# Two cross-attention stages re-ordered: the key projection two sequences ahead, and the top-k products split

## The edit

In the 16-head stage the key projection gets banks of its own, 4 to 6 (the score banks), and is issued two sequences ahead, at the end of a sequence, in two chunks and one around the last wave. The values go between wave 3 and wave 4. The waves are spread over the whole sequence, and the last unit's sums no longer cross into the next one. VectorE reads the finished sums before wave 2 and normalises them before wave 4. In the top-k stage the averaged products are issued in two halves, with two extra matmuls (keep_clock, whose results nobody reads) after the first half and two of three score chunks between the halves. The product of the joining matrix with the reciprocals goes from VectorE to ScalarE, which does it in two multiplications.

```diff
--- before.py
+++ after.py
@@ -978,7 +978,8 @@
     GS = 4 * S
     UNITS = KT // 2
     WAVES = 8
-    MAX_BANK, S_BANK, P_BANK = 0, 3, 7
+    V_WAVE = 4
+    MAX_BANK, S_BANK, KEY_BANK, P_BANK = 0, 3, 4, 7
     SUM_AT = 256
     with ExitStack() as st:
         cxt = k.sb(st, "ctx_cols", [DA, 2, NK])
@@ -1046,17 +1047,19 @@
 
             @block.tensor
             def _(pe):
-                def keys(b, par, loaded):
-                    pe.wait_ge(ctx_in[par], loaded)
-                    if since(b, 1):
-                        pe.wait_ge(tops_read, b * WAVES)
-                    for c in range(3):
-                        mm = pe.matmul(k.bank(MAX_BANK + c, 0, K3), wkt[:, :], cxt[:, par, c * K3:(c + 1) * K3], start=True,
+                def keys(b, par, loaded, chunks):
+                    if 0 in chunks:
+                        pe.wait_ge(ctx_in[par], loaded)
+                        if since(b, 2):
+                            pe.wait_ge(exp_done, (b - 1) * UNITS)
+                    for c in chunks:
+                        mm = pe.matmul(k.bank(KEY_BANK + c, 0, K3), wkt[:, :], cxt[:, par, c * K3:(c + 1) * K3], start=True,
                                        stop=True)
-                    mm.then_inc(k_ready, 1)
+                    if 2 in chunks:
+                        mm.then_inc(k_ready, 1)
 
                 def values(b, par):
-                    pe.wait_ge(k_moved, b + 1)
+                    pe.wait_ge(tops_read, b * WAVES + V_WAVE)
                     for n in range(KT):
                         mm = pe.matmul(k.bank(MAX_BANK + n // 4, (n % 4) * D, (n % 4 + 1) * D, p1=KW),
                                        cxt[:, par, n * KW:(n + 1) * KW], wva, start=True, stop=True)
@@ -1064,8 +1067,12 @@
 
                 def tops(b, par, w):
                     if w == 0:
+                        pe.wait_ge(k_moved, b + 1)
+                        pe.wait_ge(q_masked, b + 1)
+                        if since(b, 1):
+                            pe.wait_ge(tops_read, b * WAVES)
+                    elif w == V_WAVE:
                         pe.wait_ge(v_moved, b + 1)
-                        pe.wait_ge(q_masked, b + 1)
                     else:
                         pe.wait_ge(tops_read, b * WAVES + w)
                     for i in range(3 * w, 3 * w + 3):
@@ -1087,6 +1094,8 @@
                 def scores(b, par, u):
                     if u == 0:
                         pe.wait_ge(rows_moved, b + 1)
+                        if more(b):
+                            pe.wait_ge(k_moved, b + 2)
                     else:
                         pe.wait_ge(exp_done, b * UNITS + u)
                     for j in range(2):
@@ -1114,35 +1123,53 @@
                     mm.then_inc(summed, 1)
 
                 def body(i, par, b):
-                    loaded = i * 16 + 16 if par == 0 else i * 16 + 32
-                    if since(b, 1):
-                        sums(b - 1, 1 - par, UNITS - 1)
+                    other = 1 - par
                     rows(b, par)
                     if more(b):
-                        keys(b + 1, 1 - par, loaded)
+                        tops(b + 1, other, 0)
                     scores(b, par, 0)
                     if more(b):
-                        values(b + 1, 1 - par)
+                        tops(b + 1, other, 1)
                     scores(b, par, 1)
+                    if more(b):
+                        tops(b + 1, other, 2)
                     sums(b, par, 0)
+                    scores(b, par, 2)
                     if more(b):
-                        tops(b + 1, 1 - par, 0)
-                    for u in range(2, UNITS):
-                        scores(b, par, u)
-                        if more(b):
-                            tops(b + 1, 1 - par, 2 * u - 3)
-                        sums(b, par, u - 1)
-                        if more(b) and u < UNITS - 1:
-                            tops(b + 1, 1 - par, 2 * u - 2)
+                        tops(b + 1, other, 3)
+                    sums(b, par, 1)
+                    scores(b, par, 3)
+                    if more(b):
+                        values(b + 1, other)
+                    sums(b, par, 2)
+                    scores(b, par, 4)
+                    if more(b):
+                        tops(b + 1, other, 4)
+                    sums(b, par, 3)
+                    scores(b, par, 5)
+                    if more(b):
+                        tops(b + 1, other, 5)
+                    sums(b, par, 4)
+                    sums(b, par, 5)
+                    if more(b):
+                        tops(b + 1, other, 6)
+                    if before(b, 2):
+                        keys(b + 2, par, i * 16 + 32, range(2))
+                    if more(b):
+                        tops(b + 1, other, 7)
+                    if before(b, 2):
+                        keys(b + 2, par, i * 16 + 32, range(2, 3))
                 pe.wait_ge(filled, 3)
                 pe.transpose(k.bank(P_BANK, 0, D, p1=DA), wka, k.ident[:, :]).then_inc(wk_turned, 1)
                 pe.wait_ge(wk_kept, 1)
-                keys(0, 0, 16)
-                values(0, 0)
+                keys(0, 0, 16, range(3))
                 for w in range(WAVES):
+                    if w == V_WAVE:
+                        values(0, 0)
                     tops(0, 0, w)
+                pe.wait_ge(k_moved, 1)
+                keys(1, 1, 16, range(3))
                 over_pairs(pe, body)
-                sums(NB - 1, 1, UNITS - 1)
 
             @block.scalar
             def _(act):
@@ -1151,7 +1178,7 @@
                 def move_keys(b, par):
                     act.wait_ge(k_ready, b + 1)
                     act.copy(kt[:, par, :].rearrange("p (c n) -> p c n", c=3),
-                             k.ps[:, MAX_BANK:MAX_BANK + 3, 0:K3]).then_inc(k_moved, 1)
+                             k.ps[:, KEY_BANK:KEY_BANK + 3, 0:K3]).then_inc(k_moved, 1)
 
                 def move_values(b, par):
                     act.wait_ge(v_ready, b + 1)
@@ -1170,17 +1197,17 @@
 
                 def body(i, par, b):
                     move_rows(b, par)
-                    if more(b):
-                        move_keys(b + 1, 1 - par)
-                    exps(b, 0)
-                    if more(b):
-                        move_values(b + 1, 1 - par)
-                    for u in range(1, UNITS):
+                    for u in range(UNITS):
                         exps(b, u)
+                        if u == 3 and more(b):
+                            move_values(b + 1, 1 - par)
+                    if before(b, 2):
+                        move_keys(b + 2, par)
                 act.wait_ge(wk_turned, 1)
                 act.copy(wkt[:, :], k.bank(P_BANK, 0, D, p1=DA)).then_inc(wk_kept, 1)
                 move_keys(0, 0)
                 move_values(0, 0)
+                move_keys(1, 1)
                 over_pairs(act, body)
 
             @block.vector
@@ -1198,7 +1225,7 @@
                                       parts[:, par, :].rearrange("p (a c g) -> p a g c", a=2, c=3), AX.X, ALU.max,
                                       negate=True).then_inc(neg_ready, 1)
 
-                def finish(b):
+                def read_out(b):
                     dve.wait_ge(summed, b * UNITS + UNITS)
                     quad = bcast(k.quad[:, :].rearrange("p (h a) -> p h a", a=1), 2, S)
                     own(dve.tensor_tensor(own_out[:, :, :], k.bank(P_BANK, 0, GS).rearrange("p (h t) -> p h t", h=4), quad,
@@ -1207,6 +1234,8 @@
                                           k.bank(P_BANK, SUM_AT, SUM_AT + GS).rearrange("p (h t) -> p h t", h=4), quad,
                                           ALU.mult))
                     dve.sem_inc(out_read, 1)
+
+                def finish(b):
                     own(dve.tensor_reduce(num[:, :], own_out[:, :, :].rearrange("p h t -> p t h"), AX.X, ALU.add))
                     own(dve.tensor_reduce(den[:, :], own_sum[:, :, :].rearrange("p h t -> p t h"), AX.X, ALU.add))
                     own(dve.reciprocal(den[:, :], den[:, :]))
@@ -1214,17 +1243,21 @@
 
                 def body(i, par, b):
                     own.restart()
-                    if since(b, 1):
-                        finish(b - 1)
+                    for w in range(WAVES):
+                        if w == 2 and since(b, 1):
+                            read_out(b - 1)
+                        if w == V_WAVE and since(b, 1):
+                            finish(b - 1)
+                        if more(b):
+                            read_tops(b + 1, 1 - par, w)
                     if more(b):
-                        for w in range(WAVES):
-                            read_tops(b + 1, 1 - par, w)
                         negate(b + 1, 1 - par)
                 for w in range(WAVES):
                     read_tops(0, 0, w)
                 negate(0, 0)
                 over_pairs(dve, body)
                 own.restart()
+                read_out(NB - 1)
```

(82 more changed lines are left out.)

## The computation

```python
def _L2_xattn_ref(x, y, Wq, bq, Wkv, bkv, Wo, bo):
    ...
    kv = (jnp.einsum('bmc,ec->bme', y, Wkv) + bkv).reshape(b, m, h, 2 * dh)
    k, v = (kv[..., :dh], kv[..., dh:])
    scale = 1.0 / jnp.sqrt(jnp.asarray(dh, x.dtype))
    att = jax.nn.softmax(jnp.einsum('blhd,bmhd->blmh', q, k) * scale, axis=2)
    out = jnp.einsum('blmh,bmhd->blhd', att, v).reshape(b, l, d)
    return jnp.einsum('bld,ed->ble', out, Wo) + bo
```

## Baseline

| what | value |
|---|---|
| time, median of 3 runs | 4733.38 us (4730.12 to 4745.07) |
| the profiled execution's own time | 4740.81 us |
| its span | 4739.0 us |
| TensorE busy, share of the span | 3967.9 us (84%) |
| VectorE busy | 2442.8 us (52%) |
| ScalarE busy | 1845.9 us (39%) |
| top-k stage, 105 to 740 us: TensorE, VectorE, ScalarE busy | 576.65, 492.92, 339.25 us of 635 |
| top-k stage: mean granted clock of TensorE | 0.80 of full |
| 16-head stage, 2488 to 3715 us: TensorE, VectorE, ScalarE busy | 1116.28, 531.66, 420.09 us of 1227 |
| 16-head stage: mean granted clock | 0.97 |

### Its profile

The page is one execution under the profiler, slowest core; times in us unless marked ns, Lnnn a source line. Parts: engine busy times, 40 slices in busy tenths (PEclk is TensorE's granted clock), DMA queues, the critical chain, the costliest instruction groups (busy, mean ns, idle before and its releaser), DMA issues. The chain is left out here.

```text
span 4739.0 us, 84131 instructions
## 1 busy us (share of the span) xinstructions
PE 3967.9 (84%) x31843; PEld 2529.2 (53%) x31843; DVE 2442.8 (52%) x5102; ACT 1845.9 (39%) x2784; POOL 719.1 (15%) x669
## 2 busy tenths in 40 slices
PE   6998983279889997978988999999999677876898
PEld 2776762135457775535544555556555444543565
DVE  4778886722455553239953444444444444554443
ACT  4554651134434433452212333333333345554433
POOL 0444440000110000006630000000000111220100
PEclk7887876689989998989988999999999889888899
DMA  1221210001013331100000000000000000000254
GB/s 54 59 60 55 63 50 0 0 30 61 15 47 89 87 84 47 55 20 1 1 17 16 17 17 17 17 17 21 18 16 7 8 7 7 0 7 4 62 151 112
DMA packets 51709, 167.20 MB, mean 35 GB/s; under 512 B 18842, under 2 KB 20701, under 8 KB 51341
## 3 DMA queue, kind: packets, MB, share of 16 engines
q1 hardware_dynamic: 51469, 163.69, 12.1%
HBM read 162.41 MB, written 1.22 MB: 35 GB/s over the span
## 5 line engine op out<-in xcount | busy, mean ns | idle before, releaser
L1192 DVE TENSOR_REDUCE max_parts<-ps 112x3 f32<-112x1500 f32 x256 | 440.6, 1721 | 591.7 <-PE ps L1074 591.7
L1169 ACT ACTIVATE probs_t<-ps 125x1792 f32<-125x1792 f32 x192 | 319.5, 1664 | 507.7 <-PE ps L1098 507.7
L1074 PE MATMUL ps<-keys_t,q_masked 32*112 32x500 f32 x1536 | 289.0, 638 | 70.3 <-DVE max_parts L1192 68.8
L1095 PE MATMUL ps<-q_masked,keys_t 32*125 32x224 f32 x3072 | 325.2, 361 | 2.7 <-ACT probs_t L1169 1.8
L1098 PE MATMUL ps<-neg_max_rows,ones 1*125 1x224 f32 x3072 | 284.2, 353 | 0.0
L806 PE MATMUL ps<-ctx_t,q_ctx 97*112 97x500 f32 (+1 forms) x576 | 266.5, 600 | 4.7 <-ACT q_ctx L889 2.8
L1435 ACT ACTIVATE hidden<-ps,expert_w 128x448 f32<-128x448 f32 x272 | 172.5, 634 | 240.6 <-PE ps L1406 217.6
L959 DVE TENSOR_REDUCE max_parts<-ps 112x1 f32<-112x500 f32 (+1 forms) x288 | 194.4, 675 | 118.6 <-PE ps L806 112.4
L1109 PE MATMUL ps<-probs_t,values 125*32 125x224 f32 x3072 | 226.0, 367 | 32.5 <-issue 32.3
L1095 PEld LDWEIGHTS ps<-q_masked,keys_t 32*125 32x125 f32 x3072 | 202.1, 182 | 71.3 <-issue 53.6
L2137 PEld LDWEIGHTS ps<-join_norm,exps 112*125 112x125 f32 x1536 | 215.3, 229 | 41.8 <-issue 41.8
(11 more groups left out here) (419 smaller groups left out, 7563.1 us busy)
## 6 DMA issues: line engine op xcount, KB each, us to landing
ctx_t<-in_ctx_t SPq DMA_DIRECT2D x96, 562.5 KB, 5.0
ctx_r<-in_ctx_r SPq DMA_DIRECT2D x96, 509.2 KB
ctx_cols<-in_ctx_t SPq DMA_DIRECT2D x32, 562.5 KB, 4.2
gate_rows<-gates_l SPq DMA_DIRECT2D x16, 896.0 KB, 5.4
ctx_r<-in_ctx_r SPq DMA_DIRECT2D x96, 59.1 KB
expert_w<-in_L0f_e SPq DMA_DIRECT2D x9, 514.5 KB, 3.7
expert_w<-in_L1f_e SPq DMA_DIRECT2D x8, 514.5 KB, 3.6
enc_ff<-in_L2f_ff SPq DMA_DIRECT2D x4, 514.5 KB, 3.4
```

The lines of the kernel that those rows point to most:

```text
L1074: mm = pe.matmul(k.bank(MAX_BANK + i % 3, 0, K3, p1=R), qm[group(g), par, at:at + R], kt[group(g), par, c * K3:(c + 1) * K3], start=True, ...
L1095: pe.matmul(k.bank(S_BANK + g, 256 * j, 256 * j + GS, p1=KW), kt[group(g), par, n * KW:(n + 1) * KW], qm[group(g), par, g * GS:(g + 1) * G ...
L1169: act.activation(pt[:, u % 2], score_banks(), ACT.Exp).then_inc(exp_done, 1)
L1192: dve.tensor_reduce(parts[:, par, 3 * w:3 * w + 3], k.ps[0:R, MAX_BANK:MAX_BANK + 3, 0:K3], AX.X, ALU.max).then_inc(tops_read, 1)
```

## Forecast, written ahead of the run

VectorE was taken to pace the top-k stage, with TensorE next, and TensorE to be almost always busy in the 16-head stage. A gain of about 32 us plus about zero gave 4700 us, 4650 to 4752 in 8 of 10 cases.

## Timing with the edit

Change in run time: +0.86%.

The changed kernel takes 4768.91 us, median of 5 runs (4761.33 to 4812.08), against 4733.38 before (4730.12 to 4745.07): a ratio over all runs of 1.0086, 95% interval 1.0043 to 1.0128 (the two medians alone give 1.0075). It is slower by 0.9%. The profiled execution of the changed kernel is the slowest of the five, 4812.08 us, so its trace shows the loss larger than the median does: over the whole kernel TensorE's granted clock was 0.881 in it and 0.887 to 0.892 in the other runs.

What follows compares the result with a forecast made beforehand.

Steps and rivals of the forecast that it cites:

- about 32 us from moving the product join_norm off VectorE: Top-k stage: sequences drop from 17.5 to 18 us to 16.7 us, about 1.0 us times 32 sequences.
- TensorE following at 16.7 us a sequence: Top-k stage: TensorE becomes the partner on the path, 16.3 us with filler plus about 0.4 us remaining clock loss.
- a smaller loss: Top-k stage: splitting products around score chunks and filler makes low-clock stretches rarer, leaving about 0.4 us a sequence.
- strongest way to a slower kernel: Top-k stage: clock dips stay as frequent, some 1.3 us more per sequence, 42 us in all, giving 4775 us.
- to about zero: 16-head stage: some 0.5 us lost in one sequence of a pair, as much won at the loop's end in the other.
- the wait for the row maxima: 16-head stage, sequence's end: row maxima have only a third of the keys to hide behind, partly within the loop gap.
- 2.45 us issue gap: 16-head stage: gap at the loop's end, once a pair before the change; part of the new waits lies in it.

## Afterwards

### Why the prediction was wrong

The forecast was 4700 us, faster; measured was 4768.91, slower by 0.9% (interval 0.4 to 1.3%).

*The top-k stage: right, in mechanism and roughly in size.* The forecast had about 32 us from moving the product join_norm off VectorE, with TensorE following at 16.7 us a sequence. In the traces VectorE's period went from 17.5 us and a little more to 16.7 us, TensorE's is the same 16.7, and VectorE now has gaps of 0.4 to 0.9 us in most sequences while TensorE runs without one in the stretch shown, so TensorE does set the pace. With this part alone the kernel took 4700.27 us against 4741.52, ratio 0.9932, which is 32 us of 4733 (21 to 43; the medians give 41). The stage's clock also rose from 0.80 to 0.92, and of eight sequences of 19.3 to 22.7 us before one of 20.2 is left; the forecast allowed for this only as a smaller loss, so that both figures are 32 is partly luck. How much is due to the moved product and how much to the split with filler, no run separates. The forecast's strongest way to a slower kernel, that clock losses in this stage would go on as before, did not come.

*The 16-head stage: wrong, and this is the main cause.* The forecast summed the new order "to about zero", counting each wait at its own length: half a microsecond lost in one sequence of a pair, as much won in the other. At full clock that count was not bad. A sequence without a loop start took 35.75 us before and 36.3 after, half a microsecond lost; one with it took 38.4 us before, and in kernels of the new order with filler added it took 36.3 to 37.7 where the clock held, 0.7 to 2.1 us won. Over 16 pairs that is a gain of 2 to 25 us, an estimate from these sequences. The step that failed is that a wait costs its own length: the forecast foresaw the wait for the row maxima, but for this stage it had no term for TensorE's clock. The part measured about 73 us (50 to 96) where the forecast had zero. The waits moved to the sequence's end. There TensorE stands 1.0 us for the row maxima and then half a microsecond for GpSimd's masked queries in one sequence of a pair, and 1.5 to 2.0 us for the row maxima in the other. At these places its clock fell to 1.2 GHz in 24 of 27 sequences of the trace; only waves (the score products whose row maxima VectorE takes) and scores follow, each contracting 32 rows or one, and the clock stayed low for over 10 us with the engine busy 12.80 of 13.00 us in one such stretch. The stage's granted clock went from 0.97 to 0.85 and its length, in the profiled execution, from 1187 to 1312 us, while TensorE's waits in it shrank from about 103 us to about 74.

That a wait at such a place brings the fall was shown by taking one away. With the masked queries made earlier and TensorE's work the same, only the wave's wait of 0.5 us at that place goes, 7.6 us in all. The sequences that had it then took 35.7 us in 12 of 14 cases, where 11 of 14 had taken 41.9, and the kernel took 4734.80 us (ratio to the kernel before 0.9994, for 1.0086 of the whole change), at a stage clock of 0.91. The other runs agree, but they add work or change the loop, and so show less by themselves: with two useless matmuls in the gap of every sequence the kernel took 4738.10 us, at 0.94; with these and half as many loop starts 4687.37 us, at 0.95; and with the earlier mask on top 4683.55, at 0.96. By the last of these the loss of the whole change against its top-k part alone, about 73 us, is more than returned; since halving the loop starts was not tried on the old order, not all of that return need come from the loss.

*What the forecast overlooked in the diff.* GpSimd's masked queries wait for the same semaphore as before, that the keys are ready. Before, the keys were projected early in the sequence before, so the mask had time. The change issues them at the very end of a sequence, and the first wave behind it needs the mask at once: its 1.69 us on GpSimd became, in part, a wait of TensorE, 0.5 us in one sequence of a pair. The diff doesn't touch that line, and the forecast didn't follow the moved signal to its other reader.

*The loop's gap.* The forecast counted the 2.45 us issue gap before the change as a loss that the new order would partly hide. Before, the clock fell behind it in 7 of 13 loop starts, but each time for under 4 us, so that such a sequence took about 40 us for 38.4, and the stage held 0.97; the sums, with 125 contracted rows, and the keys, with 97, stood right behind the gap. In the new order waves and scores stand behind the loop start, and in the kernel with the two useless matmuls, with a gap of only 1.0 us there, such sequences took up to 42.3 us for 36.3. In that kernel, halving the loop starts removed 13 gaps of 11.6 us in all and about 7 us of waits for exponentials, and gained 51 us. That the kind of work behind a wait decides how long a fall lasts fits this, and also the run with the last sums moved, where falls were short; it was not varied by itself.

*What stays open.* The same pair of waits, 1.01 and 0.50 us, stood before a slow sequence and before a quick one in one execution. What decides between them was not isolated, and with it the spread of the runs, 4761 to 4812 us, is unexplained. Moving the last sums behind the first wave shortened the low stretches but gave more of them and no time (4782.17 us). A third of its falls stand behind waits of about 1 us for exponentials, which that order made longer, 30.6 us for 8.3; these were seen but not varied by themselves. In the fastest of these kernels, at 4683.55 us, short falls remain, and they too begin beside a wait for exponentials, of 0.45 us.

### What to carry to other kernels

Count a wait of TensorE not by its length alone but by what stands around it: 0.5 us of wait, on top of 1.0 us and with matmuls of few contracted rows behind it, cost about 6 us in most sequences here, while a 2.45 us gap with matmuls of 97 to 125 rows behind it cost 2.5 to 4.3 us. When a producer is moved, follow every reader of its semaphore, also on engines that the diff doesn't name. Where a re-ordered stage has less waiting and yet more busy time, look at the granted clock of that stage first; a filler matmul or one earlier wait is a cheap test.

### What the runs showed of the hardware

A busy TensorE can stay at 1.2 GHz: busy 12.80 of 13.00 us at a granted clock of 0.50, with waves (32 rows of the array contracted) and scores only; it rose again within the first sums, whose contraction has 125 rows. The Trainium skill, page "TensorE: Matmul & The Clock Gate", section "What's actually happening", says that the throttled state is the default and that activity releases it. The trace agrees on the two levels, 0.50 and 1.00 of full; on the release it differs, since by this row an engine busy 12.80 of 13.00 us stayed at the lower one, and here the measurement decides.

The Trainium skill, same page, section "HAM oscillation — how this bites in real kernels", tells of a kernel that falls to the low clock once per tile behind waits for DMA. The trace agrees that it recurs: here it happened in 24 of 27 sequences, behind waits of 1.0 and 0.5 us or of 1.5 to 2.0 us, but for other engines, and taking the 0.5 us away (7.6 us in all) was worth about 44 us. Before the change it happened as well, in 7 of 13 loop starts behind 2.4 to 2.6 us, and lasted under 4 us.
